# Output tiles with tokens on the partitions, and no transposes at a sequence's end

## What was changed

The operands of attend, cross and the products r and v of the ffn swap places, so that OUT, the ffn and its gate have tokens on the partitions. The four transposes and their semaphore are gone, and the residual add reads the gated product from SBUF. The next use of OUT waits for the gated product, not for the residual add. gT is renamed g_act, and sgT is renamed sg.

```diff
 def r_stage(s):
-    pe.matmul(MI[:, :], small_wT[:, 0:D], xr[:, :], start=True, stop=True).then_inc(r_filled, 1)
+    for j in range(NT):
+        last = pe.matmul(MI[:, j * D:(j + 1) * D], xr[:, j * P:(j + 1) * P], small_wT[:, 0:D],
+                         start=True, stop=True)
+    last.then_inc(r_filled, 1)
 def v_stage(s):
-    pe.matmul(MI[:, :], small_wT[:, 2 * D:3 * D], k_act[:, :], start=True, stop=True)\
-        .then_inc(v_filled, 1)
+    for j in range(NT):
+        last = pe.matmul(MI[:, j * D:(j + 1) * D], k_act[:, j * P:(j + 1) * P],
+                         small_wT[:, 2 * D:3 * D], start=True, stop=True)
+    last.then_inc(v_filled, 1)
 def attend(s, par, j):
     if j == 0:
-        need(pe, y_ready, s)
+        need(pe, sg_ready, s)
...
-        last = pe.matmul(OUT[:, j * P:(j + 1) * P], vp[j % 2][:, h * D:(h + 1) * D],
-                         attT[j % 2][:, h, :], start=(j == 0 and h == 0), stop=(h == H - 1))
+        last = pe.matmul(OUT[:, j * D:(j + 1) * D], attT[j % 2][:, h, :],
+                         vp[j % 2][:, h * D:(h + 1) * D], start=(j == 0 and h == 0), stop=(h == H - 1))
 def cross(s, j, half):
-        last = pe.matmul(OUT[:, j * P:(j + 1) * P], state[:, h, :], p_dec[:, h, :],
+        last = pe.matmul(OUT[:, j * D:(j + 1) * D], p_dec[:, h, :], state[:, h, :],
                          start=(h == 0), stop=False)
-def finish(s):
-    pe.wait_ge(sg_ready, s + 1)
-    for j in range(NT):
-        last = pe.transpose(OUT[:, j * P:(j + 1) * P], sgT[:, j * P:(j + 1) * P], ident[:, :])
-    last.then_inc(outT_filled, 1)
...
     if j == 0:
         r_stage(s)
-        if s > 0:
-            finish(s - 1)
         factorsT_stage((j + 1) % 2, g + 2)
...
 # VectorE, at j == 0 of the next sequence (and once more at the end)
-    dve.tensor_tensor(sgT[:, :], OUT[:, :], gT[1 - par][:, :], ALU.mult).then_inc(sg_ready, 1)
+    dve.tensor_tensor(sg[:, :], OUT[:, :], g_act[1 - par][:, :], ALU.mult).then_inc(sg_ready, 1)
...
-    dve.wait_ge(outT_filled, s)
+    dve.wait_ge(sg_ready, s)
     dve.wait_ge(residual_in, s * 16)
-    dve.tensor_tensor(y_flat, OUT[:, :], y_flat, ALU.add)\
+    dve.tensor_tensor(y_flat, sg[:, :], y_flat, ALU.add)\
         .then_inc(y_ready, 1)
```

More of the change, by code:

```diff
@@ L109, in build @@
         f_exp = sb("f_exp", [P, T])
-        gT = pair("gT", [P, T])
+        g_act = pair("g_act", [P, T])
         zb = sb("zb", [P, NT, H])
@@ L116, in build @@
         q_decay = pair("q_decay", [P, NT, H, 2])
-        sgT = sb("sgT", [P, T])
+        sg = sb("sg", [P, T])
         y = sb("y", [P, NT, D])
@@ L197, in build @@
         fsig_done = sem("fsig_done")
-        gT_ready = sem("gT_ready")
+        g_ready = sem("g_ready")
         proj_filled = sem("proj_filled")
@@ L232, in build @@
         sg_ready = sem("sg_ready")
-        outT_filled = sem("outT_filled")
         y_ready = sem("y_ready")
@@ L592, in _ @@
             attend(NSEQ - 1, 1, NT - 1)
-            finish(NSEQ - 1)
         @block.scalar
@@ L851, in silu_stage @@
                 dve.wait_ge(fsig_done, s * 2 + 2)
-                dve.tensor_tensor(gT[par][:, :], ffn[:, :], f_exp[:, :], ALU.mult).then_inc(gT_ready, 1)
+                dve.tensor_tensor(g_act[par][:, :], ffn[:, :], f_exp[:, :], ALU.mult).then_inc(g_ready, 1)
             def setup_stage(n):
@@ L930, in run @@
                         dve.wait_ge(av_done, g)
-                        dve.wait_ge(gT_ready, s)
-                        dve.tensor_tensor(sgT[:, :], OUT[:, :], gT[1 - par][:, :], ALU.mult).then_inc(sg_ready, 1)
+                        dve.wait_ge(g_ready, s)
+                        dve.tensor_tensor(sg[:, :], OUT[:, :], g_act[1 - par][:, :], ALU.mult).then_inc(sg_ready, 1)
                     if j == 0:
@@ L1005, in _ @@
             dve.wait_ge(av_done, NSEQ * NT)
-            dve.wait_ge(gT_ready, NSEQ)
-            dve.tensor_tensor(sgT[:, :], OUT[:, :], gT[1][:, :], ALU.mult).then_inc(sg_ready, 1)
-            dve.wait_ge(outT_filled, NSEQ)
+            dve.wait_ge(g_ready, NSEQ)
+            dve.tensor_tensor(sg[:, :], OUT[:, :], g_act[1][:, :], ALU.mult).then_inc(sg_ready, 1)
+            dve.wait_ge(sg_ready, NSEQ)
             dve.wait_ge(residual_in, 16 * NSEQ)
-            dve.tensor_tensor(y_flat, OUT[:, :], y_flat, ALU.add).then_inc(y_ready, 1)
+            dve.tensor_tensor(y_flat, sg[:, :], y_flat, ALU.add).then_inc(y_ready, 1)
         @block.gpsimd
```

## What the kernel has to compute

```python
xn = layernorm(x)
q, k, v = xn @ Wq.T, xn @ Wk.T, xn @ Wv.T           # 8 heads of 128
q, k = rms_norm(q) * qk_gain, rms_norm(k)
g = sigmoid(xn @ Wg.T + bg)
y_in = softmax(where(mask, q @ k.T / sqrt(128), -inf)) @ v   # within a chunk
for n in chunks:                                     # across chunks
    y_cross[n] = q[n] @ state
    state = state * prod(g[n]) + k[n].T @ v[n]
s = (y_in + y_cross) @ Wo.T
xr = mu_r * xn + (1 - mu_r) * xn_prev
xk = mu_k * xn + (1 - mu_k) * xn_prev
ffn = sigmoid(xr @ W_r.T) * (square(relu(xk @ W_k.T)) @ W_v.T)
out = x + s * silu(ffn)
```

## The kernel as it stood

| | before |
|---|---|
| median of 3 runs | 1045.46 us (1044.93 to 1045.63) |
| profiled execution | 1047.06 us |
| its span | 1045.3 us |
| granted TensorE clock, share of full speed | 0.991 |
| PE busy | 965.9 us (92%) |
| DVE busy | 892.7 us (85%) |
| ACT busy | 710.8 us (68%) |
| POOL busy | 595.7 us (57%) |
| chain that ended last | PE 61%, DVE 27%, issue 4%, ACT 4%, POOL 2% |

### One profiled run, no edit

One profiled execution on the slowest core, in us unless ns is written; L12 is line 12 of the kernel. 1 busy time (PEld: TensorE's weight loads), 2 busy tenths in 40 slices (PEclk: granted clock), 3 DMA queues, 4 the chain that ended last, 5 costly groups with the idle time before them and its releaser, 6 DMA issues.

```text
span 1045.3 us, 17878 instructions
## 1 busy us (share of the span) xinstructions
PE 965.9 (92%) x5820; PEld 787.3 (75%) x5820; DVE 892.7 (85%) x1448; ACT 710.8 (68%) x2969; POOL 595.7 (57%) x511
## 2 busy tenths in 40 slices
PE   5889999898999989999898999989999898999995
PEld 4678777786877878777786877878777786877885
DVE  4399888989888898988989988898988989988895
ACT  4666677676775766677676776766677576776761
POOL 1265665655566465665655566475664656566482
PEclk9899999999999999999999999999999999999997
DMA  4122222122132132222123132122223123122121
GB/s 108 42 102 80 74 82 101 52 82 102 52 112 81 45 110 82 71 83 102 51 83 111 42 113 82 51 103 82 71 82 103 51 82 112 42 103 82 56 87 51
DMA packets 40988, 83.67 MB, mean 80 GB/s; under 512 B 3512, under 2 KB 32576, under 8 KB 32704
## 3 DMA queue, kind: packets, MB, share of 16 engines
q1 hardware_dynamic: 40896, 82.53, 22.3%
HBM read 77.80 MB, written 4.72 MB: 79 GB/s over the span
## 4 chain that ended last, share of the span: by engine, by line
PE 61%; DVE 27%; issue 4%; ACT 4%; POOL 2%; DMA 1%; SPq 1%; POOLq 0%; ACTq 0%; DVEq 0%
PE PJ L409 26%; PE OUT L451 9%; PE SC L554 8%; DVE xn L800 6%; PE OUT L459 5%; PE SC L439 4%; DVE r_sig L835 3%; ACT vp L688 3%; POOL att L1103 2%; DVE total L977 2%; DVE p_q L926 2%; PE BK L431 1%; DVE own L956 1%; PE MI L394 1%; PE MI L380 1%
## 5 line engine op out<-in xcount | busy, mean ns | idle before, releaser
L674 ACT ACTIVATE wqk_in<-PJ 128x128 f32<-128x128 f32 x1024 | 272.5, 298 | 14.5 <-PE PJ L409 11.0
L674 ACT ACTIVATION_READ_ACCUMULATOR wqk_in<-PJ 128x1 f32 x1024 | 232.6, 230 | 0.0
L1103 POOL TENSOR_TENSOR att<-own,inv_total 64x512 f32<-64x512 f32 x64 | 94.8, 1481 | 183.8 <-DVE inv_total L979 183.7
L409 PE MATMUL PJ<-w_hi,xT_hi 128*128 128x512 f32 x384 | 184.1, 479 | 13.0 <-ACT vp L688 11.7
L1070 POOL TENSOR_TENSOR wo_in<-p_q,q_decay 128x512 f32<-128x512 f32 x96 | 126.2, 1333 | 64.9 <-DVE p_q L926 64.9
L926 DVE TENSOR_TENSOR p_q<-p_raw,factors 128x512 f32<-128x512 f32 x128 | 95.9, 789 | 70.0 <-DMA factors<-factors_hbm 68.2
L409 PE MATMUL PJ<-w_hi,xT_lo 128*128 128x512 f32 x384 | 151.6, 395 | 0.0
L409 PE MATMUL PJ<-w_lo,xT_hi 128*128 128x512 f32 x384 | 150.7, 392 | 0.0
L1081 POOL TENSOR_TENSOR v_lo<-wv_in,v_hi 128x512 fp32r<-128x512 f32 x96 | 124.5, 1317 | 23.1 <-ACT v_hi L627 23.1
L554 PEld LDWEIGHTS SC<-xT,p_q 128*128 128x128 f32 x1024 | 125.8, 194 | 9.3 <-DVE p_q L926 3.1
L451 PEld LDWEIGHTS OUT<-attT,vp 128*128 128x128 f32 x1024 | 127.1, 196 | 6.2 <-issue 0.8
(11 more groups left out here) (145 smaller groups left out, 2009.6 us busy)
## 6 DMA issues: line engine op xcount, KB each, us to landing
factors<-factors_hbm SPq DMA_DIRECT2D x64, 1024.0 KB, 4.6
xs<-in_x SPq DMA_DIRECT2D x16, 256.0 KB, 5.1
y<-in_x SPq DMA_DIRECT2D x16, 256.0 KB, 2.7
out<-y SPq DMA_DIRECT2D x16, 256.0 KB, 2.4
factors_hbm<-factorsT SPq DMA_DIRECT2D x64, 8.0 KB, 1.3
wqk_in<-in_Wq SPq DMA_DIRECT2D x1, 512.0 KB, 4.5
wqk_in<-in_Wk SPq DMA_DIRECT2D x1, 512.0 KB, 5.7
wo_in<-in_Wo SPq DMA_DIRECT2D x1, 512.0 KB, 5.0
```

Of the source, the lines that this page charges most:

```text
L409: last = pe.matmul(pb[:, :], lhsT, rhs, start=(i == 0), stop=(i == len(hi_lo_pairs) - 1))
L674: last = act.activation(squared[:, k * HB + i, :], PJ[k % 2][:, i * D:(i + 1) * D], ACT.Square, accum_out=ssq[b][:, k * HB + i:k * HB + i ...
L1103: pool.tensor_tensor(att[b][CH:P, :, CH:P], own[b][CH:P, :, :], inv_total[b][CH:P, :].rearrange("p (h o) -> p h o", o=1) .broadcast_to([CH ...
```

## Expected

It took each sequence's start as bound by a chain from TensorE through ScalarE's V copy and exp to VectorE. A gain of 0.14 us a sequence, 2.1 us, plus 0.5 at the end made 2.6: 1042.9 us, range 1038.0 to 1051.5.

## Measured

The kernel needs nearly the same time, 0.44% more.

| | before | after |
|---|---|---|
| median of 6 runs | 1045.55 us (1043.20 to 1047.90) | 1050.55 us (1048.76 to 1051.40) |
| ratio | | 1.0044, 95% interval 1.0027 to 1.0062 |
| profiled execution, its span | 1047.06, 1045.3 us | 1050.01, 1048.2 us |
| granted TensorE clock | 0.991 | 0.988 |
| one ordinary sequence, residual add to residual add | 62.59 us | 62.82 us |

The changed kernel is slower by 0.44%; by that ratio, which is one of means, it is 4.6 us, and the medians lie 5.0 us apart. The loss is spread over all sequences, and the end gained 0.73 us.

The account below looks back on a forecast made before the run.

Parts of the forecast that it names:

- The gain of the transposes: Start of each sequence: four transposes leave the chain, V copy, exp and row sums start 0.44 us earlier, 6.6 us in all.
- The residual add goes first: VectorE's add, starting 0.04 us before GpSimd, goes first; GpSimd's scaling of V then ends about 0.55 us later.
- The way to a slower time that the prediction named: GpSimd first, add waits about 0.93 us, less 0.44 a sequence: 1052.3 us; slower by over 0.2% had chance 0.26.
- The wait of p_q: VectorE's product p_q, behind GpSimd's delayed scaling of V, must wait some 0.3 us in each sequence.
- a net of 0.14 us gained a sequence: Each sequence: 0.44 us of transposes removed, less p_q's wait of some 0.3 us; 2.1 us in all.
- The end: Behind the last sequence: another 0.5 us gained without the transposes.

## Review

### Why the prediction was wrong

The main cause of the outcome is one operand. The residual add now reads two operands from SBUF while GpSimd scales V; GpSimd's two products take 2.55 us for 2.04, VectorE's next product p_q ends 0.25 us later, and nothing on the chain gives it back: a sequence takes 62.82 us for 62.59, which is 15 x 0.23 = 3.5 us. With this operand changed alone in the kernel before, the kernel took 1051.58 us against 1046.54 (ratio 1.0041); with it alone put back to PSUM in the changed kernel, 1044.89 (0.9982).

**The gain of the transposes: the step that failed.** The prediction took the 0.44 us of four transposes off every sequence (6.6 us), since the chain of waits passes through them, and let the V copy, the exp and the row sums behind them start that much earlier. Measured, it was 0.00: the row sums came 6.65 us behind the start of the gated product before and 6.66 after. Without the transposes and with nothing else changed the kernel took 0.9994 (0.9981 to 1.0006) of the time before, and TensorE idled 0.37 us where they had been. The chain follows only one release at each step, here the transposes. The other one, the rms factors from ScalarE, ended 0.05 us before TensorE's factors product began, with the transposes and without them, and was not looked up. ScalarE's norm waits for VectorE's statistics, which stand behind the gated product: with the statistics moved ahead of that product, the factors product came 0.42 us earlier, measured from the end of attend. In the changed kernel itself the factors product came earlier only in the last sequence, which has no norm of a next one: 3.71 us behind the gated product's start, and 4.11 before. There, too, the row sums gained nothing (6.82 us for 6.78).

**The residual add goes first: right.** It started 0.03 us ahead of GpSimd and kept its 0.68 us. The way to a slower time that the prediction named, GpSimd first and 0.93 us lost by the add, did not occur.

**The wait of p_q: right, and nearly of the right size.** Some 0.3 us was forecast, and it was 0.25. Forecast was a net of 0.14 us gained a sequence; with the transposes worth nothing it became 0.23 us lost.

**The end: 0.5 us forecast, 0.73 measured**, since the hand-over between TensorE and VectorE went with the transposes (2.18 us from the end of attend to the end of the add, now 1.45).

**TensorE's clock: not in the sum.** In the profile after, it fell to half three times for 3.4 us inside the loop, and those sequences took some 0.5 us more. So 3.5 + 1.6 - 0.7 = 4.4 us, beside the 4.6 us of the ratio. The 1.6 us are an estimate from one profiled execution of each kernel. Over the timed runs the mean granted clock was 0.9865 after (6 runs) and 0.9896 before (25 runs, 0.984 to 0.996). The two profiled spans differ by only 2.9 us, in part because in that one execution of the kernel before the last tile ran longer at half clock (its last attend 3.66 us in place of 3.27). The falls in the loop do not go with the operand as such. There were four in the profile of the operand changed alone, but four as well with the operand in PSUM and the statistics first; there was one in the kernel before without transposes, and none in the changed kernel with the operand put back. They do go with TensorE's wait for the norm's output: behind the first sequence it was 1.34 to 1.40 us in the three kernels with three or four falls, and 1.09 to 1.15 us in the three with one or none. That the wait brings them on was not tested by itself.

The Trainium skill, page "SBUF — State Buffer", section "SBUF: two separate sides", says that a VectorE instruction with two SBUF inputs and a GpSimd one that reads SBUF take a shared port pair as an exclusive lock, the one that starts first for its whole length. The runs agree: the same add, at the same offset from GpSimd, costs GpSimd 0.51 us with two SBUF operands and nothing with one in PSUM. Which of the two goes first can't be read off the recorded starts alone, as the last part shows.

### What to carry to other kernels

Before an item on the chain of waits is counted as a gain, look up every other release of whatever comes behind it: if one comes as late to within a few hundredths of a microsecond, as here, there is nothing to gain. An operand moved from PSUM to SBUF can cost more than the work that it saves, and the bill comes to the other engine and then, one instruction later, to the first one. Where two engines meet within a few tenths of a microsecond, a gain ahead of them can turn the order round and be lost there, so the meeting points behind the change need a look as well.

### What the runs showed of the hardware

- Of VectorE and GpSimd, the one whose record starts first does not always go first. With GpSimd's add on r recorded 0.13 us ahead of VectorE's subtraction, as in the kernel before, the subtraction kept its 0.67 us and GpSimd took 1.70; recorded 0.25 us ahead, as with the statistics moved ahead of the gated product, GpSimd took 1.04 and the subtraction 1.33. So the lead that decides lies between the two. Whether GpSimd needs the operands only somewhat after its recorded start, or VectorE somewhat before its own, was not measured.
- The one that goes second grows by nearly the recorded overlap. The first half of the scaling of V grew by 0.51 us (1.04 to 1.55) and overlaps the add by 0.65; GpSimd's add on r grew by 0.66 (1.04 to 1.70) and overlaps the subtraction by 0.80. Both are 0.14 us less, and an estimate from these two puts the lead that decides there, which fits the 0.13 and 0.25 us above.
- The spread of one kernel's runs goes with TensorE's granted clock: the 25 runs of the kernel before went from 1043.47 us at 0.996 to 1049.47 us at 0.984.
